# Holding 192 channels as 128 rows and folded 64-row parts in two MLP stages, with the adapter's routing moved into the second

## The edit

The norms ahead of the two MLPs get `fold`: as each tile of 288 tokens is normalised, two DMAs copy channels 96 to 127 below channels 0 to 95 (`xl`, 128 rows), and channels 128 to 191 into `xr`, where the first 1152 tokens lie on rows 0 to 63 and the last 1152 on rows 64 to 127. The MLP goes over three pairs of tiles, one from each half of the tokens. Up: two matmuls with 128 rows and two with 64 rows (rows 0 to 63, rows 64 to 127) for each 128 hidden units of a pair. Down: 128 columns for each tile into a bank of its own, then 64 columns for both tiles, into rows 0 to 63 and 64 to 127 of one bank. The residual keeps its 96-row form, so ScalarE copies what lies on other rows into `tail` (five copies a pair) before VectorE adds it. The adapter's products become one matmul group of 56 columns, and its routing runs beside the first pairs' up products; the gated hidden values are awaited before the adapter's matmul in the first pair's down product. Loops become straight code.

```diff
--- before.py
+++ after.py
     e = m.eps[0:P, 0:1] if eps == 1e-5 else m.eps[0:P, 1:2]
     with nc.Block() as block:
         @block.sync
         def _(sp):
             load(sp)
+            if fold is not None:
+                xl, xr = fold
+                for g in range(steps):
+                    if beta is None:
+                        sp.wait_ge(s_scaled, g + J + 1)
+                    else:
+                        sp.wait_ge(s_shifted, 2 * g + 2)
+                    half, at = divmod(g, steps // 2)
+                    sp.dma_start(xl[P:128, g * n:g * n + n], final[0:32, 1, g * n:g * n + n]).then_inc(s_folded, 16)
+                    sp.dma_start(xr[64 * half:64 * half + 64, at * n:at * n + n], final[32:P, 1, g * n:g * n + n]
+                                 ).then_inc(s_folded, 16)
+                sp.wait_ge(s_folded, 32 * steps)
 
         @block.gpsimd
...
-def mlp_block(nc, m, name, load, x, w1, b1, w2, evacuate, func, extra=None):
...
+def mlp_block(nc, m, name, load, w, xl, xr, b1, b2, func, adapter=None):
+
+
+
+    n, chunks, PAIRS, LONG, HALF = WIDE, HID // 128, T // WIDE // 2, 128, T // 2
+    s = carve(m.scratch[:], {f"hidden{j}": (128, (chunks, 2, n), F32) for j in range(2)} | {"tail": (P, (2, n), F32)})
+    sems = signals(nc, name, "up", "hidden", "long", "rest", "first", "moved", "second")
+    s_up, s_hidden, s_long, s_rest, s_first, s_moved, s_second = sems
+    up = lambda p, k: m.psum[:, 2 * ((chunks * p + k) % 2):2 * ((chunks * p + k) % 2) + 2, 0:n]
+    tokens = lambda p, a: slice(HALF * a + n * p, HALF * a + n * p + n)
+    both = lambda t, p: t.rearrange("p (a t) -> p a t", a=2)[:, :, n * p:n * p + n]
+    rest_of = lambda a: slice(64 * a, 64 * a + 64)
     with nc.Block() as block:
...
             pe.wait_ge(m.loaded, m.due)
-            with pe.Fori(0, T // n // 2) as i:
-                for j in range(2):
-                    g = 2 * i + j
+
+            def ups(p):
+                for k in range(chunks):
+                    if chunks * p + k >= 2:
+                        pe.wait_ge(s_hidden, chunks * p + k - 1)
+                    for a in range(2):
+                        nc.tensor.matmul(up(p, k)[:, a, :], w["W1L"][:, k * 128:k * 128 + 128], xl[:, tokens(p, a)],
+                                         start=True, stop=False)
+                    for a in range(2):
+                        last = nc.tensor.matmul(up(p, k)[:, a, :], w["W1R"][rest_of(a), k * 128:k * 128 + 128],
+                                                xr[rest_of(a), n * p:n * p + n], start=False, stop=True)
+                    last.then_inc(s_up, 1)
+
+            def down(p):
+                pe.wait_ge(s_hidden, chunks * p + chunks)
+                if p:
+                    pe.wait_ge(s_first, p)
+                    pe.wait_ge(s_moved, p)
+                h = s[f"hidden{p % 2}"]
+                for a in range(2):
                     for k in range(chunks):
-
-                        pe.wait_ge(s_hidden, chunks * g + k + 1)
-                        for c in range(2):
-                            last = nc.tensor.matmul(up(j * chunks + k), w1[:, c, k * 128:k * 128 + 128],
-                                                    x[:, c, span(g, n)], start=c == 0, stop=c == 1)
-                        last.then_inc(s_up, 1)
-                for j in range(2):
-                    g = 2 * i + j
-                    pe.wait_ge(s_hidden, chunks * g + chunks + 4)
-                    pe.wait_ge(s_out, 2 * g + 2)
-                    for c in range(2):
-                        out = m.psum[0:P, 4 + 2 * j + c, 0:n]
-                        for k in range(chunks):
-                            last = nc.tensor.matmul(out, w2[:, k, c * P:c * P + P], s[f"hidden{j}"][:, k, :],
-                                                    start=k == 0, stop=k == chunks - 1 and extra is None)
-                        if extra is not None:
-                            last = nc.tensor.matmul(out, extra[0][:, c * P:c * P + P],
-                                                    extra[1][:, span(g, n)], start=False, stop=True)
-                        last.then_inc(s_down, 1)
+                        last = nc.tensor.matmul(m.psum[:, 4 + a, 0:n], w["W2"][:, k, 0:LONG], h[:, k, a, :],
+                                                start=k == 0, stop=k == chunks - 1 and not adapter)
+                    if adapter:
+                        pe.wait_ge(adapter.S["gated"], 1)
+                        last = nc.tensor.matmul(m.psum[:, 4 + a, 0:n], w["up"][:, 0:LONG], adapter.hidden[:, tokens(p, a)],
+                                                start=False, stop=True)
+                last.then_inc(s_long, 1)
+                for k in range(chunks):
+                    for a in range(2):
+                        last = nc.tensor.matmul(m.psum[rest_of(a), 6, 0:n], w["W2"][:, k, LONG:D], h[:, k, a, :],
+                                                start=k == 0, stop=k == chunks - 1 and not adapter)
+                if adapter:
+                    for a in range(2):
+                        last = nc.tensor.matmul(m.psum[rest_of(a), 6, 0:n], w["up"][:, LONG:D],
+                                                adapter.hidden[:, tokens(p, a)], start=False, stop=True)
+                last.then_inc(s_rest, 1)
+
+            if adapter:
+                adapter.tensor(pe)
+            ups(0)
+            for p in range(1, PAIRS):
+                ups(p)
+                down(p - 1)
+            down(PAIRS - 1)
 
         @block.scalar
         def _(act):
-            nc.scalar.preload_act_table_set(GELU)
-            act.sem_inc(s_hidden, 4)
             act.wait_ge(m.loaded, m.due)
-            with act.Fori(0, T // n // 2) as i:
-                for j in range(2):
-                    g = 2 * i + j
-                    act.wait_ge(s_down, 2 * g + 2)
-                    for k in range(chunks):
-                        act.wait_ge(s_up, chunks * g + k + 1)
-                        nc.scalar.activation(s[f"hidden{j}"][:, k, :], up(j * chunks + k), func,
-                                             bias=b1[:, k:k + 1]).then_inc(s_hidden, 1)
+
+            def activate(p):
+                if p >= 2:
+                    act.wait_ge(s_rest, p - 1)
+                for k in range(chunks):
+                    act.wait_ge(s_up, chunks * p + k + 1)
+                    nc.scalar.activation(s[f"hidden{p % 2}"][:, k, :, :], up(p, k), func, bias=b1[:, k:k + 1]
+                                         ).then_inc(s_hidden, 1)
+
+            def move(p):
+                act.wait_ge(s_long, p + 1)
+                if p:
+                    act.wait_ge(s_second, p)
+                nc.scalar.activation(s["tail"][0:32, :, :], m.psum[96:128, 4:6, 0:n], ACT.Copy)
+                act.wait_ge(s_rest, p + 1)
+                for a in range(2):
+                    for q in range(2):
+                        last = nc.scalar.activation(s["tail"][32 + 32 * q:64 + 32 * q, a, :],
+                                                    m.psum[64 * a + 32 * q:64 * a + 32 * q + 32, 6, 0:n], ACT.Copy)
+                last.then_inc(s_moved, 1)
+
+            if adapter:
+                adapter.scalar(act)
+            activate(0)
+            if adapter:
+                adapter.exponential(act)
+            for p in range(1, PAIRS):
+                activate(p)
+                move(p - 1)
+            move(PAIRS - 1)
 
         @block.vector
         def _(dve):
-            dve.sem_inc(s_out, 4)
             dve.wait_ge(m.loaded, m.due)
-            with dve.Fori(0, T // n // 2) as i:
-                for j in range(2):
-                    g = 2 * i + j
-                    for c in range(2):
-                        dve.wait_ge(s_down, 2 * g + c + 5)
-                        product = m.psum[0:P, 4 + 2 * j + c, 0:n]
-                        evacuate(dve, c, g, product).then_inc(s_out, 1)
-    finish(nc, sems)
+            if adapter:
+                adapter.vector(dve)
+            for p in range(PAIRS):
+                dve.wait_ge(s_long, p + 1)
+                h = both(m.h[:, 0, :], p)
+                nc.vector.scalar_tensor_tensor(out=h, in0=m.psum[0:P, 4:6, 0:n], scalar=b2[:, 0:1], in1=h,
+                                               op0=ALU.add, op1=ALU.add).then_inc(s_first, 1)
+                dve.wait_ge(s_moved, p + 1)
+                h = both(m.h[:, 1, :], p)
+                nc.vector.scalar_tensor_tensor(out=h, in0=s["tail"], scalar=b2[:, 1:2], in1=h, op0=ALU.add, op1=ALU.add
+                                               ).then_inc(s_second, 1)
+    finish(nc, sems + (adapter.sems if adapter else []))
```

The adapter as a class, whose vector steps are the former ones up to the last two lines:

```diff
+class Adapter:
...
+    def __init__(self, nc, m, w, xl, xr, logits, hidden, gates, dram_logits, dram_gates):
+        self.nc, self.m, self.w, self.xl, self.xr = nc, m, w, xl, xr
+        self.logits, self.hidden, self.gates = logits, hidden, gates
...
+    def tokens(self, p, a):
```

(184 more changed lines are left out.)

## The program it belongs to

```python
# layer 0, last step
n2 = _ln(h, g2, b2)
ffn = jax.nn.gelu(n2 @ W1 + bf1, approximate=False) @ W2 + bf2       # 192 -> 768 -> 192
return h + ffn

# layer 2
orig_out = jax.nn.gelu(x @ w1 + b1, approximate=False) @ w2 + b2     # 192 -> 768 -> 192
gate_probs = jax.nn.softmax(xf @ router_w + router_b, axis=-1)       # 3 experts
topk_probs, topk_idx = jax.lax.top_k(gate_probs, TOP_K)              # 2 of 3
topk_probs = topk_probs / (topk_probs.sum(axis=-1, keepdims=True) + 1e-06)
onehot = jax.nn.one_hot(topk_idx, NUM_EXPERTS, dtype=xf.dtype)
comb_w = (onehot * topk_probs[..., None]).sum(axis=1)
down = jnp.einsum('td,edr->ter', xf, w_down)                         # rank 8 for each expert
act = jax.nn.gelu(down, approximate=False)
up = jnp.einsum('ter,erd->ted', act, w_up) * SCALING
moe_out = jnp.einsum('ted,te->td', up, comb_w)
return orig_out + moe_out.reshape(orig_shape)
```

## Baseline

| | |
|---|---|
| Time, median of 3 (lowest, highest) | 2936.8 us (2935.87, 2942.21) |
| Profiled execution: its own time, its span | 2945.87 us, 2944.1 us |
| Busy of the span: TensorE, its weight loads | 80%, 53% |
| Busy of the span: VectorE, ScalarE, GpSimd | 47%, 37%, 34% |
| Granted TensorE clock over the span | 0.882 |
| Gelu of 128x384 (mean of one) | 0.58 us |
| Addition of 96x384 to the residual (one) | 0.61 us |
| Issue of the logits' store to the issue of the load that waits for it | 1312.57 to 1314.70 us |

### One profiled run, no edit

The page is one execution under the profiler, slowest core; times in us unless marked ns, Lnnn a source line. Parts: engine busy times, 40 slices in busy tenths (PEclk is TensorE's granted clock), DMA queues, the critical chain, the costliest instruction groups (busy, mean ns, idle before and its releaser), DMA issues. The chain is left out here.

```text
span 2944.1 us, 41359 instructions
## 1 busy us (share of the span) xinstructions
PE 2369.3 (80%) x11142; PEld 1574.7 (53%) x11142; DVE 1370.0 (47%) x2376; ACT 1097.1 (37%) x2374; POOL 1006.6 (34%) x943
## 2 busy tenths in 40 slices
PE   7876489889799978968886777775399996996895
PEld 5653366555355455734453333334288874884785
DVE  2555643312688632320366999994011113775111
ACT  0234121143666531242356666654122223231232
POOL 0000432200266410000002888883344331444565
PEclk9777797799799989989986999996699997998897
DMA  3001100001000022000000000000265543000675
GB/s 135 11 25 32 37 1 0 24 16 45 0 1 0 1 74 62 0 18 3 8 6 0 1 0 0 0 0 27 78 174 161 164 131 96 9 11 4 164 179 146
DMA packets 82759, 135.82 MB, mean 46 GB/s; under 512 B 31273, under 2 KB 61773, under 8 KB 79266
## 3 DMA queue, kind: packets, MB, share of 16 engines
q1 hardware_dynamic: 61888, 117.54, 12.5%
q0 software_dynamic: 20800, 17.47, 3.9%
HBM read 112.85 MB, written 22.11 MB: 46 GB/s over the span
## 5 line engine op out<-in xcount | busy, mean ns | idle before, releaser
L3226 DVE TENSOR_TENSOR scratch<-scratch,psum 128x512 f32<-128x512 f32 (+1 forms) x116 | 73.9, 637 | 488.4 <-ACT scratch L3204 488.4
L2222 POOL TENSOR_TENSOR scratch<-scratch 128x864 f32<-128x864 f32 x128 | 257.2, 2012 | 31.2 <-DVE scratch L2276 28.3
L2276 DVE TENSOR_TENSOR_SCAN scratch<-psum,scratch 128x864 f32<-128x864 f32 x128 | 250.4, 1957 | 22.3 <-POOL scratch L2202 4.3
L1344 POOL TENSOR_TENSOR scratch<-full,scratch 128x576 f32<-128x576 f32 x96 | 134.8, 1404 | 272.7 <-ACT scratch L1300 249.5
L3152 PE MATMUL psum<-scratch,full 128*128 128x256 f32 (+1 forms) x928 | 212.9, 373 | 0.0
L2175 ACT ACTIVATE psum<-full,rates 128x280 f32 (+1 forms) x384 | 170.4, 486 | 113.7 <-DVE scratch L2276 113.7
L2101 PE MATMUL psum<-scratch,identity 128*128 128x512 f32 (+1 forms) x512 | 209.3, 533 | 0.0
L3152 PEld LDWEIGHTS psum<-scratch,full 128*128 128x128 f32 (+1 forms) x928 | 162.2, 188 | 39.3 <-issue 27.7
L3071 POOL DMA_INDIRECT scratch<-rows,scratch x108 | 102.7, 951 | 214.1 <-PE psum L3134 187.4
L3204 ACT ACTIVATE scratch<-psum 128x512 f32<-128x512 f32 (+1 forms) x116 | 64.7, 557 | 247.3 <-PE psum L3156 247.3
L3167 PE MATMUL psum<-full,scratch 128*128 128x192 f32 (+1 forms) x928 | 154.6, 326 | 0.0
(11 more groups left out here) (458 smaller groups left out, 4767.4 us busy)
## 6 DMA issues: line engine op xcount, KB each, us to landing
full<-a_w SPq DMA_DIRECT2D x24, 1152.0 KB, 5.2
full<-f_Wgu SPq DMA_DIRECT2D x22, 696.0 KB, 6.1
full<-a_w SPq DMA_DIRECT2D x24, 576.0 KB
full<-f_W SPq DMA_DIRECT2D x16, 576.0 KB, 4.1
full<-f_Wdown SPq DMA_DIRECT2D x22, 348.0 KB
sums<-zeros SPq DMA_DIRECT2D x24, 288.0 KB
scratch<-patches SPq DMA_DIRECT2D x8, 864.0 KB, 4.4
full<-sums SPq DMA_DIRECT2D x24, 288.0 KB, 6.2
```

The lines of the kernel that those rows point to most:

```text
L1344: nc.gpsimd.tensor_tensor(s[f"b{p % 2}"], delta[:, part(p):part(p) + 1, span(i, N)].broadcast_to([128, 2, N]), s[f"bc{p % AHEAD}"], ALU.mu ...
L2222: nc.gpsimd.tensor_tensor(s[f"b{q % 2}"], s["dtx"], s[f"bc{q % 2}"].broadcast_to([128, C, N]), ALU.mult).then_inc(S["b"], 1)
L2276: nc.vector.tensor_tensor_scan(flat(s[f"h{q % 2}"]), a[q % 2], flat(s[f"b{q % 2}"]), 0.0, ALU.mult, ALU.add).then_inc(S["scan"], 1)
```

## A guess before measuring

TensorE was taken to bound both MLP stages, latency the adapter stage. Savings of 40 us (MLPs) and 32 us (routing), less 17 us given back, made 55 us off: 2881 us, range 2862 to 2903.

## On the chip

The kernel now needs 2.2% less time.

| | before | after |
|---|---|---|
| Time, median | 2937.16 us | 2874.46 us |
| Lowest to highest | 2935.87 to 2942.21 us | 2872.35 to 2875.66 us |
| Ratio to before, 95% interval | | 0.9783 [0.9766, 0.9800] |
| Profiled execution: time, span | 2945.87, 2944.1 us | 2874.22, 2872.4 us |
| Granted TensorE clock over the span | 0.882 | 0.889 |

A forecast was written before the change was run, and what follows sets the result against it.

The forecast's parts named there:

- Pairs at 0.6 of a full record: Both MLPs: adjacent 64-row or 64-column matmuls overlap at 0.6, cutting TensorE time by a fifth, saving 19 and 21 us.
- The two MLPs: Layers 0 and 2: TensorE falls from 96.5 to 77 and 107.1 to 86 us, less 5 us given back each.
- 5 us given back by copies that trail the matmuls: Each MLP's end: last down product waits for copies, five copies and wide additions trail the last matmul; 5 us each.
- The routing: Layer 2: the 42.7 us adapter stage leaves the path, about 9 us of routing products come; net saving 32 us.
- The stall of 2 us: Layer 2's MLP: perhaps 2 us of stall left with the 19.3 us chain beside the first two pairs' up products.
- Given back by the fold: Norms ahead of both MLPs: the last fold's DMA adds an estimated 3.5 us to each.
- The way to a slower kernel: Halves do not overlap (40 us lost), routing chain exposed behind Gelus (19 us lost): about 2941 us; slower 0.03.

## Review

### Why the prediction was right

The forecast was 2881 us (range 2862 to 2903), and the kernel took 2874.46 us where it had taken 2937.16. The main cause is that matmuls with 64 rows, or with 64 columns, run side by side in pairs on the two halves of TensorE. With everything else of the change in place and only the two members of each pair put on the same half of the array, the kernel took 2937.06 us beside 2935.96 before, a ratio of 1.0003 [0.9993, 1.0013]: the whole gain went. The second cause is that the adapter's routing through DRAM runs beside the MLP's up products: made to end before them, it cost 25 us (2899.38 us), 21.14 of them one wait of TensorE. The two add up to more than the gain, since the layout's copies, waits and changes of form, by an estimate 13 us for each MLP, are paid in either case.

Point by point:

- **Pairs at 0.6 of a full record: right in the sum, from two unlike parts.** A 64-column record in the down product took 0.168 us against 0.331, 0.51 of it; a 64-row one in the up product 0.230 us. In the up product the forms change after every four records, and each change costs about 0.17 us: an up product took 2.33 us, where its records at the down product's rates make 2.00. With half as many changes, a pair of up products took 4.27 us in place of 4.66, 0.20 us for each change; with both members of a pair on one half, where nothing overlaps, an up product still took 0.3 us more than eight full records. The forecast took 0.6 from two other places of the kernel, 0.57 for 64 rows and 0.63 for 64 columns; the 0.57 came from layer 3's routed experts, which change form after every eight records. It had no term for the changes. The Trainium skill, "TensorEngine Tiling (Array Packing)", section "Tiling Modes", Key Properties, says that changing the tiling mode drains TensorE; the trace is in line with it, at 0.16 to 0.20 us a change, and does not show what the engine does in this time.
- **The two MLPs: forecast to be 14 and 16 us shorter, measured 13.4 and 16.2, partly by luck.** For layer 0 the forecast was 19 us less of TensorE and 5 us given back by copies that trail the matmuls. TensorE's time fell by 16.5 us (96.0 to 79.5, with 77 forecast), and its idle time grew by 3.1 us (2.9 to 6.0): both terms were about 2 us too large, and the errors cancel. The copies and the addition behind the last matmul and the wait before the last down product do take 5.2 us, but the kernel before had a tail of its own, which the forecast did not subtract. Layer 2's MLP is alike: TensorE 19.4 us less (107.1 to 87.7) with 21 forecast, idle time 3.1 us more with 5 forecast.
- **The routing: a saving of 32 us forecast, 34.3 measured** (42.7 us of the adapter's own stage against 8.4 us of routing products at the head of the MLP, with 9 forecast). The stall of 2 us at the adapter's matmul did not come: the gated values were ready 2.1 us before it, although the chain had grown from 19.3 to 28.3 us. Of the 34.3 us, the overlap with the up products is worth the 21.14 us of the wait above; another 12.5 us are the way to the logits' store, 22.8 us before and 10.3 after.
- **Given back by the fold: 3.5 us for each norm, measured 4.1 and 4.0.** The estimate had one DMA's hop behind the last tile. In fact SyncE issues the last eight copies 0.63 us apart, and 4.4 us pass from the first issue to the last.
- **The missing term: the stretches behind the MLPs.** The touched stages make 55.8 us; the forecast had 55. The measured gain is 7 us larger, mostly because the norm and the stages behind each MLP, which are not touched, together became 3.7 and 4.1 us shorter. Two traces of the kernel before agree on their lengths to 0.05 us, and with only layer 0 changed only the stretch behind layer 0's MLP shrank, so it follows the change. Behind layer 0's MLP it is the granted clock, a mean between the levels of 1.2 and 2.4 GHz: the norm there runs at 0.86 where it had 1.00 and takes 3.7 us longer, and the 72 TensorE records after it run at 0.89 where they had 0.73 and take 28.6 us in place of 35.2. With the pairs on one half the clock over these 72 records is 0.70, and the stretch is 7.1 us longer than in the changed kernel. Behind layer 2's MLP the clock over 40 us is 0.82 where it was 0.76; that this makes the 4.1 us was not shown, and with the order of the up products changed these 4.1 us were gone, in a run on a chip where the kernel before took 7 us longer too. Why the low spells lie as they do was not tried.
- **The way to a slower kernel** had the halves not overlapping (40 us lost) and the routing exposed. Neither happened; the first would have cost more than its 40 us: 46 in the products, 48 in the stretches with the MLPs, and 12.6 more in those behind them.

Which of the fewer and wider routing products, the five table loads fewer and the dropped barrier shortened the way to the logits' store was not tried.

### What to carry to other kernels

A dimension of 192 is better held as 128 and 64 than as twice 96 where TensorE bounds the stage: the 64s of two token halves, on different halves of the array, cost about half a full matmul each, and the layout costs DMA copies, PSUM copies and changes of form that can be counted beforehand (with no overlap to pay for them, layer 0's norm and MLP were 13.7 us longer than in the old layout). Count only what the old kernel does not pay already. Order the products so that the form changes seldom, and put a latency chain beside work that does not need its result. When a change shortens a stage, compare the untouched stages as well, and take a second trace of the old kernel: one stretch here differed by 7 us between two traces of the same kernel, others repeated to 0.05 us and moved only with the change.

### What the runs showed of the hardware

- Two products on the same half of the array gain nothing from being small: 64-column records there took 47.7 / 144 = 0.331 us, a full one's price, and 0.170 us on different halves. 64-row records took 0.37 us there at full clock, as much as the 128-row ones beside them, and 0.21 us on different halves.
- A change between 128-row and 64-row matmuls costs 0.16 to 0.20 us; a saving of 6.3 us in the two MLPs by halving these changes did not show in the whole (ratio 0.9785 against 0.9783).
- The granted clock of untouched work moves with what ran before it: the 72 TensorE records named above had 0.73, 0.89 or 0.70, depending on how the MLP before them was built, and took 35.2, 28.6 or 36.6 us. Two executions of one kernel had the same 0.73 and 35.21 us.
